# Low one-hot columns of the table of free places built on ACT by two activations instead of on DVE by one comparison

### What is the reference?

```python
edge_index = jnp.stack([src, dst])                    # dst is sorted
h = jnp.maximum(_layernorm(x, axis=-1), 0.0)
x = x + _L0_gnn_ref(h, edge_index, L0_gnn_W, L0_gnn_b)   # h[src], segment_sum by dst
...
x = x + _L3_gnn_ref(h, edge_index, ...)
```

### What does the change do?

The low one-hot, `iota == elo`, is no longer written by DVE. ACT writes `(iota - elo)^2` into the buffer, waits for it (`aq`), and replaces it by `relu(1 - x)`, which is 1 where the square was 0, and 0 elsewhere. For that DVE negates `elo` once (`el`). ACT does twelve columns (three windows) after each batch of its layer norm; PE waits for both halves (`fo` of DVE, `ao` of ACT). DVE still writes the high part.

```diff
@@ arrange, scalar
+            def low_columns(w):
+
+                for c in range(w * J, (w + 1) * J):
+                    x = free[c % RF][:, 0:P]
+                    if c < RF:
+                        act.wait_ge(s["hm"], TILES)
+                    after(act, s["fm"], c - RF + 1)
+                    nc.scalar.activation(x, m.iota2[:, 0:P], ACT.Square, bias=elo[:, c:c + 1]).then_inc(s["aq"], 1)
+                    act.wait_ge(s["aq"], c + 1)
+                    nc.scalar.activation(x, x, ACT.Relu, bias=m.ones[:, 0:1], scale=-1.0).then_inc(s["ao"], 1)
+
             for q in range(BATCHES + 1):
...
                     r.then_inc(s["no"], 1)
+                if 16 <= q + 1 <= 32:
+                    if q == 15:
+                        act.wait_ge(s["el"], 1)
+                    for w in range(3 * (q - 15), min(3 * (q - 15) + 3, EW)):
+                        low_columns(w)
@@ arrange, tensor
                 pe.wait_ge(s["fo"], c + 1)
+                pe.wait_ge(s["ao"], c + 1)
@@ arrange, vector, vacant
-                    nc.vector.tensor_scalar(free[c % RF][:, 0:P], m.iota2[:, 0:P], elo[:, c:c + 1], None, ALU.is_equal)
@@ arrange, vector, before the first window
+            nc.vector.tensor_scalar(elo, elo, -1.0, None, ALU.mult).then_inc(s["el"], 1)
```

More of the change, by code:

```diff
@@ L514, in arrange @@
     ln_buffers(m)
-    names = ("io d dx dz ke pv oh hm fo fm st tr kq kb kd pl ot sl tq ft it pm pq sx sb l1 bs ba ve sq rc ds nb no "
+    names = ("io el aq ao d dx dz ke pv oh hm fo fm st tr kq kb kd pl ot sl tq ft it pm pq sx sb l1 bs ba ve sq rc ds nb no "
              + " ".join(f"ge{k} se{k}" for k in range(RE)) + " " + " ".join(f"lz{k} fz{k} sc{k}" for k in range(RZ)))
```

### What did one profiled run look like?

The page is one execution under the profiler, slowest core; times in us unless marked ns, Lnnn a source line. Parts: engine busy times, 40 slices in busy tenths (PEclk is TensorE's granted clock), DMA queues, the critical chain, the costliest instruction groups (busy, mean ns, idle before and its releaser), DMA issues. The chain is left out here.

```text
span 6649.6 us, 80509 instructions
## 1 busy us (share of the span) xinstructions
PE 4588.7 (69%) x21855; PEld 2868.4 (43%) x21855; DVE 4912.7 (74%) x10887; ACT 3027.8 (46%) x6119; POOL 3264.0 (49%) x3345
## 2 busy tenths in 40 slices
PE   3665478866697888945998996686876877767000
PEld 1433366745443433423776664354443544434000
DVE  8997677889767567687556987787877878778443
ACT  2333244444444434445333553386766867667000
POOL 3434676754471643702554444617256172460777
PEclk7756699988898989977999998999988999889555
DMA  4644398889753535545445776676665766668444
GB/s 158 193 161 140 95 288 267 263 258 290 228 156 95 155 105 145 153 124 169 151 151 184 248 246 193 184 261 206 217 220 180 257 207 217 220 182 239 152 152 145
DMA packets 1092817, 1272.52 MB, mean 191 GB/s; under 512 B 138249, under 2 KB 696326, under 8 KB 1092053
## 3 DMA queue, kind: packets, MB, share of 16 engines
q1 hardware_dynamic: 825262, 841.06, 38.9%
q0 software_dynamic: 119168, 259.73, 15.3%
q10 hardware_dynamic: 147946, 166.58, 7.0%
HBM read 751.05 MB, written 525.91 MB: 192 GB/s over the span
## 5 line engine op out<-in xcount | busy, mean ns | idle before, releaser
L828 POOL DMA_INDIRECT pool<-HA,src x1568 | 1519.4, 969 | 1681.5 <-POOLq L55 1080.7
L88 PE MATMUL ps<-ident,pool 128*128 128x128 f32 (+1 forms) x5684 | 895.9, 287 | 626.1 <-DVE pool L1786 245.4
L88 PEld LDWEIGHTS ps<-ident,pool 128*128 128x128 f32 (+1 forms) x5684 | 685.7, 147 | 1169.0 <-issue 873.5
L835 DVE TENSOR_TENSOR_SCAN ps<-keep,ps 128x512 f32<-128x512 bf16 x392 | 506.4, 1292 | 530.3 <-ACT ps L1736 271.5
L464 ACT ACTIVATE pool<-pool,wide 128x128 f32<-128x128 f32 x1568 | 627.0, 480 | 241.8 <-DVE wide L456 232.1
L828 POOL DMA_INDIRECT pool<-HB,src x392 | 407.6, 1040 | 465.5 <-PE ps L1473 175.2
L828 POOL DMA_INDIRECT pool<-HC,src_c x392 | 380.4, 970 | 418.7 <-POOLq L55 299.8
L1908 PE MATMUL ps<-pool,w_sb 128*128 128x512 f32 x980 | 518.7, 613 | 60.0 <-DMA w_sb<-in_L_gnn_W_dram 46.7
L1953 POOL DMA_INDIRECT pool<-XZ,perm x392 | 388.3, 990 | 297.4 <-PEq L1941 178.2
L1524 DVE TENSOR_TENSOR pool<-pool,ps 128x512 f32<-128x512 f32 x392 | 266.7, 681 | 257.2 <-PE ps L1436 256.7
L1444 PE MATMUL ps<-pool 128*128 128x512 f32 x784 | 403.6, 597 | 31.4 <-DVE pool L835 31.4
(11 more groups left out here) (314 smaller groups left out, 10663.9 us busy)
## 6 DMA issues: line engine op xcount, KB each, us to landing
pool<-HA SPq DMA_DIRECT2D x728, 256.0 KB, 2.7
HA<-pool SPq DMA_DIRECT2D x388, 256.0 KB, 2.7
HA<-pool ACTq DMA_DIRECT2D x340, 256.0 KB, 2.9
Z<-pool SPq DMA_DIRECT2D x240, 256.0 KB
pool<-Z SPq DMA_DIRECT2D x240, 256.0 KB
XH<-pool SPq DMA_DIRECT2D x97, 512.0 KB, 3.8
pool<-XH SPq DMA_DIRECT2D x194, 256.0 KB, 5.2
HB<-pool ACTq DMA_DIRECT2D x194, 256.0 KB, 3.2
```

Of the source, the lines that this page charges most:

```text
L88: t = nc.tensor.transpose(out[:, j * p:(j + 1) * p], tile[:p, j * P:(j + 1) * P], ident[:p, :p])
L828: pool.indirect_dma_start(out=out[:, j, :], out_offset=None, in_=table, in_offset=bass.IndirectOffsetOnAxis(ap=cols[:, w * J + j:w * J + j ...
L835: return nc.vector.tensor_tensor_scan(out, m.keep[:, w * WIN:(w + 1) * WIN], x, 0.0 if before is None else before[:, WIN - 1:WIN], ALU.mul ...
```

### How fast was the old version?

| what | before |
|---|---|
| median of 3 runs | 6643.06 us |
| profiled execution, its own time | 6651.31 us |
| its span | 6649.6 us |
| DVE busy | 4912.7 us (74%) |
| PE busy | 4588.7 us (69%) |
| ACT busy | 3027.8 us (46%) |
| POOL busy | 3264.0 us (49%) |
| granted clock over the span | 0.858 |

### What did the forecast say?

ACT was to bound the column stage: 147 us of columns plus 54 us of normalization, 201 us for DVE's 144.5 us. That gave +55 us, taken as +60 us with costlier operands: 6703 us, range 6680 to 6735.

### What happened to the run time?

The kernel now needs 0.75% more time.

| what | before | after |
|---|---|---|
| median | 6644.08 us (6 runs, 6639.2 to 6646.01) | 6692.99 us (6 runs, 6689.47 to 6697.58) |
| ratio | | 1.0075, 95% interval 1.0062 to 1.0088 |
| profiled execution, its span | 6649.6 us | 6695.9 us |
| DVE busy | 4912.7 us | 4881.1 us |
| ACT busy | 3027.8 us | 3163.0 us |

The kernel is 48.9 us slower: 6692.99 less 6644.08. The spans of the two profiled executions differ by 46.3 us only, since these took 7.2 us (before) and 4.6 us (after) more than the medians.

A forecast was written before the change was run, and what follows sets the result against it.

The forecast's parts named there:

- DVE sets the pace before, and the stage's length goes straight to the end: Column stage: DVE busy 49.11 of 50 us, next stage as full, so a longer stage moves the end equally.
- The terms of the sum: ACT in the column stage: 147 us for 196 columns plus 54 us for 16 normalizations, 201 us for DVE's 144.5 us.
- a column at 0.75 us on ACT: ACT's two chained instructions for each column: 0.39 us, a hand-over of 0.04 us and 0.32 us; 147 us for 196.
- the hand-over: Between ACT's two chained instructions of a column, the second waiting for the first's end: 0.04 us, an estimate.
- The eight applies and the root: Normalization staying on ACT: 8 instructions of 0.40 us and a root of 0.2 us, 3.4 us a batch, 54 us for 16.
- an allowance of 5 us for costlier operands: Column stage: up to 15 us more if column operands and waits cost more; +60 us taken where the sum gave +55.
- DVE's relief: Comparison taken off DVE: some 0.2 us a column, 40 us in all; DVE's own need falls to about 105 us.
- the ring of six columns lets DVE do its normalization step while ACT finishes the last columns, so ACT waits for nothing: Column stage: ACT never waits for DVE; its head start is at most six columns, some 2 us net.
- Nothing later has slack to give it back: After the column stage: no later part makes up any of the +60 us.
- The rival with a faster kernel, at about 6603 us: Column stage: ACT overlaps so well that DVE stays the bound at some 105 us; faster was given 3%.

### Why the prediction held, and what it missed

**The main cause: ACT was given more work than DVE gave up, in a stage that DVE alone had paced, and every microsecond of that stage counts.** In the changed kernel a batch of twelve columns takes ACT 12 x 0.72 us for the columns and 3.2 us for the normalization, 11.9 us, where DVE had needed 8.9 us for everything; measured from root to root it is 12.0 us. ACT was busy for 48.26 us of 50, DVE for 28.09. Over some 16 batches that makes 49 us, and the finished table was read out 49.0 us later (407.5 for 358.5 us). The kernel took 6692.99 us for 6644.08. The load is shown to be a bound by itself in two ways: with the eight apply instructions spread between the columns, so that PE no longer stood still, the kernel took 6687.66 us and the batch 11.9 us, with ACT hardly ever waiting; and with the loop described below opened and ACT's column cut from 0.72 to 0.58 us, the batch was 10.18 us with ACT busy all of the time, and the kernel took 6665.91 us.

**DVE sets the pace before, and the stage's length goes straight to the end.** The prediction said so, and it held: the delay was 49.0 us at the end of the table, 49.5 and 49.8 us at two later places, and 48.9 us in the medians. So close an agreement is in part luck: in the six kernels of the experiments the change of the median and the change at the end of the table, each against the kernel before, lie 2.3 to 8.2 us apart.

**The terms of the sum.** The prediction put a column at 0.75 us on ACT, from a duration of 0.39 us, a hand-over of 0.04 us and a distance of 0.32 us. Twelve columns take 8.71 us in the trace, 0.726 us each: the square lasts 386 ns, its successor starts 0.41 or 0.42 us after it, and the next square 0.31 us later. No row stood behind the hand-over; the trace has 0.03 us (0.42 less 0.386). Over 196 columns that is 5 us less. The eight applies and the root were put at 3.4 us a batch and took 3.2 or 3.35 us in turn, since the root starts while the last column's instruction still runs: some 2 us less. And an allowance of 5 us for costlier operands was not needed. The forecast was 60 us more than before, and 48.9 us were measured, 11 us apart; these three sizes of terms make 12 us of it, and what is left is small and goes the other way.

The Trainium skill, "ScalarE: Activation LUTs", section "What ACT_TABLE_LOAD costs", has an activation with a pointer operand as bias at about 280 ns and 0.833 ns an element, and back-to-back ones overlapping by about 93 ns; an estimate from that is 387 ns for 128 elements, and starts 294 ns apart. The trace agrees: 386 ns, and 0.29 us apart where no instruction waited for the one just before it (each square issued ahead of the second instruction of the column before).

**DVE's relief.** The prediction held that taking the comparison off DVE gains nothing, because ACT takes over as the bound. DVE was busy for 111 of 193 us in the changed stage and mostly waited for PE in the rest. With the comparisons back on DVE and ACT doing its work into buffers that nobody reads, the table was read out only 3.2 us later; the kernel took 6702.62 us, 9.6 us more, on another chip, and of the part outside the stage no trace shows the place.

**The step that failed: "the ring of six columns lets DVE do its normalization step while ACT finishes the last columns, so ACT waits for nothing".** Nearly true in the changed kernel, where ACT waited some 0.16 us in every second batch, but by a coincidence, and the reason was wrong. There is a second bound of the same length, a loop through the work of three engines: DVE's normalization step, ACT's root and its eight applies (3.1 us), ACT's first columns, PE, and DVE's last columns, which must wait for free buffers, then DVE's step again. With half of the columns back on DVE, ACT's own work is only 6 x 0.726 + 3.2 = 7.6 us a batch, and yet the batch stayed at 11.89 us and the kernel at 6702.3 us, with ACT waiting 2.84 us for DVE's step and 0.31 us for its factors. With ACT's column shortened to 0.58 us and nothing else changed, ACT simply waited 1.4 us for DVE in each batch, and the kernel took 6690.31 us. Moving the eight applies behind the columns took the loop away: the kernel with half of the columns on DVE fell from 6702.3 to 6641.18 us, and the one with the shortened column from 6690.31 to 6665.91 us. PE's clock was granted at 0.50 in a part of each round; what that adds to the loop was not tested apart from the order. The Trainium skill, "TensorE: Matmul & The Clock Gate", section "Architectural detail: the array is 16× 32×32, not 1× 128×128", calls ScalarE and VectorE strict first-in first-out; the traces agree, since ACT never started a column ahead of an apply that stood before it in the program, even when the column's buffer was free: with half of the columns on DVE, PE had emptied all six buffers by 291.9 us, and ACT ran its applies from 292.54 us and began its first column at 295.63 us.

**"Nothing later has slack to give it back"**: true in the changed kernel, by the later places above. The rival with a faster kernel, at about 6603 us, supposed DVE to stay the bound; ACT's 0.726 us a column ruled it out: 12 columns alone take it 8.71 us, nearly the 8.9 us of the whole batch before.

### What carries over to other kernels?

Before work is moved to an idle engine, add up what it then does in one period, with the distance from one instruction to the next and with the wait of an instruction for its predecessor's result, and compare it with the period of the busy engine: 12 x 0.726 + 3.2 = 11.9 us for 8.9 us told the outcome. Then follow the program order of every engine once around the ring of buffers: a block of other work ahead of the shared one (here 3.1 us of applies) counts as part of the loop, though no engine is full, and here sharing the load did not help until the order was changed. When a cut in a full engine's work brings nothing, look at what that engine waits for afterwards; two bounds of equal length must both be lowered. Once they are, look for the next one: here it was rows of `x` that arrived late, for 8.6 us.

### What did the runs show that was not expected?

PE's granted clock was not the higher, the shorter PE's pauses were. In the changed kernel PE stood still for up to 4.5 us a batch and the clock over 260 to 310 us was 0.77, a mix of 2.4 and 1.2 GHz, with PE busy for 33.14 us. With the applies spread, PE's waits for ACT were at most 0.2 us, and the clock was granted at 0.50, that is 1.2 GHz, over the same stretch:

```profile
220.00:225.00 5.00, 2.09 (x9) 0.97 (x7) 3.80 (x19) 3.50 (x11) 0.00 (x0) 1.00 0.85 281
225.00:230.00 5.00, 4.15 (x9) 2.48 (x10) 2.77 (x11) 4.84 (x14) 0.00 (x0) 0.53 0.77 273
...
260.00:310.00 50.00, 45.59 (x102) 25.25 (x102) 29.95 (x119) 48.35 (x140) 16.87 (x18) 0.50 0.43 139
```

In its first batch PE worked through twelve columns in one burst, and the clock rose to 1.00. PE then stood still for 2.2 us and went on one column at a time, at ACT's pace instead of in bursts; the clock fell between 225 and 226 us and stayed at 0.50. PE was busy for 45.59 of 50 us at that clock, close to being the next bound, but the batch remained at ACT's 11.9 us, so it cost nothing here. Why the even flow had the lower clock was not tested.
